# Gather offsets read in place and straight-line sums in a graph network kernel on one core

## The edit

In both score stages the gathers read their row numbers from `arr["src"]` itself. The tile idx, ScalarE's copies into it and their semaphores go. In place of the wait for a copy, GpSimd waits from the fifth step on for the score of the step that last used the slot. GpSimd's loops in those stages are written out in Python. In both sums the loops of SyncE, GpSimd, ScalarE, VectorE and TensorE are written out as well; registers get a name for each iteration. Loops of the other engines in graph_scores_and_experts, and SyncE's in attention_scores, stay.

```diff
+def gather_rows(nc, pool, table, got, src, gathered, step):
+    slot = step % SLOTS
+    for k in range(UNIT):
+        at = step * UNIT + k
+        nc.gpsimd.indirect_dma_start(
+            got[:, slot, k, :], None, table,
+            bass.IndirectOffsetOnAxis(ap=src[:, at:at + 1].bitcast(u32), axis=0)).then_inc(gathered[slot], 16)
...
 # attention_scores, GpSimd
-            at = windows_at(marks["sorted"][0]) // SLOTS
-            with pool.Fori(0, at) as t:
-                group(t)
-            second.windows(pool)
-            with pool.Fori(at, steps // SLOTS) as t:
-                group(t)
+            for s in range(steps):
+                if s == windows_at(marks["sorted"][0]):
+                    second.windows(pool)
+                if s >= SLOTS:
+                    pool.wait_ge(stored[s % SLOTS], s // SLOTS * 16 + 16)
+                    pool.wait_ge(scored, s - SLOTS + 3)
+                gather_rows(nc, pool, table, got, arr["src"], gathered, s)
...
 # attention_scores, ScalarE
-                act.wait_ge(scored, s + 1)
-                indices((s + 2) % SLOTS, slice((s + 2) * UNIT, (s + 3) * UNIT))
...
 # graph_scores_and_experts, GpSimd
-            gather_rows(nc, pool, table, got, idx, indexed, pool_aside, gathered, steps)
+            for s in range(steps):
+                if s >= SLOTS:
+                    pool.wait_ge(scored, s - SLOTS + 3)
+                gather_rows(nc, pool, table, got, arr["src"], gathered, s)
...
 # graph_scores_and_experts, ScalarE
-                    act.wait_ge(scored, g * GROUP + (s + 1))
-                    act.sem_inc(act_aside, 1)
-                    indices((s + 2) % SLOTS, bass.ds((g * GROUP + (s + 2)) * UNIT, UNIT))
...
 # attention_sums: sync, gpsimd, scalar, vector, tensor alike
-            with pe.Fori(0, steps // SLOTS) as t:
+            for t in range(steps // SLOTS):
...
 # graph_sums: sync, vector, scalar, gpsimd, tensor alike
-            with pe.Fori(0, steps // DEEP) as t:
+            for t in range(steps // DEEP):
                 for s in range(DEEP):
-                    regs = [pe.alloc_register(f"ev2_place{s}_{k}") for k in range(STEP)]
+                    regs = [pe.alloc_register(f"ev2_place{t}_{s}_{k}") for k in range(STEP)]
                     pe.load(regs, place[0:1, bass.ds(t * (DEEP * STEP) + s * STEP, STEP)])
```

More of the change, by code:

```diff
@@ L787, in attention_scores @@
         got = sb("got", [P, SLOTS, UNIT, 2 * D])
-        idx = sb("idx", [P, SLOTS, UNIT], i32)
         OL = sb("OL", [P, 2, UNIT, P])
@@ L796, in attention_scores @@
         second = EdgeSort(nc, ctx, "s2", CHUNKS2, edges[0], edges[1], sorted_to, consts, [bank], bank[:, 0:512], flip)
-        indexed, hot, turned, turned_sb, queried, scored, multiplied, pool_aside = (
-            sem(n) for n in ("indexed", "hot", "turned", "turned_sb", "queried", "scored", "multiplied",
-                             "pool_aside"))
+        hot, turned, turned_sb, queried, scored, multiplied = (
+            sem(n) for n in ("hot", "turned", "turned_sb", "queried", "scored", "multiplied"))
         stored = [sem(f"stored{i}") for i in range(SLOTS)]
@@ L839, in _ @@
         def _(pool):
[L840 to L848, removed]
-            second.clear(pool)
-            at = windows_at(marks["sorted"][0]) // SLOTS
-            with pool.Fori(0, at) as t:
-                group(t)
-            second.windows(pool)
-            with pool.Fori(at, steps // SLOTS) as t:
-                group(t)
+            second.clear(pool)
+            for s in range(steps):
[5 more added lines that the diff above has]
+                gather_rows(nc, pool, table, got, arr["src"], gathered, s)
         @block.sync
@@ L881, in _ @@
         def _(act):
-            def indices(slot, at):
-                nc.scalar.activation(idx[:, slot, :], arr["src"][:, at], ACT.Copy).then_inc(indexed, 1)
             def turn_copy(half):
                 nc.scalar.activation(OLT[:, half], OT[half][:], ACT.Copy).then_inc(turned_sb, 1)
-            indices(0, slice(0, UNIT))
-            indices(1, slice(UNIT, 2 * UNIT))
             act.wait_ge(turned, 1)
@@ L980, in graph_scores_and_experts @@
         YP = [ctx.enter_context(nc.psum_tensor(f"es2_YP{i}", [P, 512], f32)) for i in range(2)]
-        indexed, hot, turned, turned_sb, queried, scored, copied, pool_aside, act_aside = (
-            sem(n) for n in ("indexed", "hot", "turned", "turned_sb", "queried", "scored", "copied", "pool_aside", "act_aside"))
+        hot, turned, turned_sb, queried, scored, copied = (
+            sem(n) for n in ("hot", "turned", "turned_sb", "queried", "scored", "copied"))
         hid, hid_sb, summed, taken, held = (sem(n) for n in ("hid", "hid_sb", "summed", "taken", "held"))
@@ L1199, in _ @@
         def _(sp):
-            with sp.Fori(0, steps // SLOTS) as t:
+            for t in range(steps // SLOTS):
                 for slot in range(SLOTS):
@@ L1212, in _ @@
             nc.gpsimd.memset(AGG[:], 0.0).then_inc(cleared, 1)
-            with pool.Fori(0, steps // SLOTS) as t:
+            for t in range(steps // SLOTS):
                 for slot in range(SLOTS):
@@ L1224, in _ @@
         def _(act):
-            with act.Fori(0, steps // SLOTS) as t:
+            for t in range(steps // SLOTS):
                 for slot in range(SLOTS):
@@ L1245, in _ @@
             dve.sem_inc(added, CR)
-            with dve.Fori(0, steps // SLOTS) as t:
+            for t in range(steps // SLOTS):
                 for slot in range(SLOTS):
                     half = slot % 2
-                    tiles = load_tiles(dve, f"ev1_dve{slot}", arr, bass.ds(t * SLOTS * UNIT + slot * UNIT, UNIT))
+                    tiles = load_tiles(dve, f"ev1_dve{t}_{slot}", arr, bass.ds(t * SLOTS * UNIT + slot * UNIT, UNIT))
                     for k in range(UNIT):
@@ L1316, in _ @@
         def _(sp):
-            with sp.Fori(0, steps // DEEP) as t:
+            for t in range(steps // DEEP):
                 for s in range(DEEP):
@@ L1336, in _ @@
             dve.sem_inc(summed, DEEP)
-            with dve.Fori(0, steps // DEEP) as t:
+            for t in range(steps // DEEP):
                 for s in range(DEEP):
@@ L1384, in _ @@
             fill(0, 0)
-            with act.Fori(0, steps // DEEP - 1) as t:
+            for t in range(steps // DEEP - 1):
                 group(t, DEEP + 1)
@@ L1390, in _ @@
         def _(pool):
-            with pool.Fori(0, steps // DEEP) as t:
+            for t in range(steps // DEEP):
                 for s in range(DEEP):
```

## What the kernel has to compute

```python
# L0_gnn: graph attention, 100000 edges, 8 heads of 32
k = einsum('nhd,hde->nhe', (h @ Wk.T + bk), rel_att)
v = einsum('nhd,hde->nhe', (h @ Wv.T + bv), rel_msg)
score = einsum('ehd,ehd->eh', q[dst], k[src]) * rel_pri / sqrt_dk
attn = softmax of score over the edges of each dst
agg = segment_sum(v[src] * attn[:, :, None], dst)

# L0_ffn: router on a second graph (131072 edges + loops), then 4 dense experts
e = leaky_relu(a_src[src] + a_dst[dst], 0.2)
alpha = softmax of e over the edges of each dst
agg = segment_sum(h[src] * alpha[:, :, None], dst)     # 4 heads x 4 experts
out = sum over experts of g * (gelu(x @ W1 + b1) @ W2 + b2)
```

## Where the time went without the edit

| | |
|---|---|
| median of 3 runs | 6169.17 us (6167.7 to 6210.46) |
| profiled execution | 6153.78 us, span 6152.0 us |
| busy over the span | PE 74%, PEld 59%, POOL 58%, DVE 53%, ACT 44% |
| L732, 1088 gathers of graph_scores_and_experts | busy 1064.5 us, mean 978 ns |
| L846, 832 gathers of attention_scores | busy 813.3 us, mean 978 ns |
| L1273, PE in attention_sums, 1664 matmuls | mean 438 ns, first and last start 1643.8 and 2206.0 us |
| L1415, PE in graph_sums, 1088 matmuls | first and last start 3970.3 and 4198.9 us |

### Its profile

How to read it: one execution, slowest core, us unless ns; L and a number is a source line. 1 busy time by engine, 2 the same in 40 slices (tenths; PEclk the granted TensorE clock), 3 DMA queues, 4 the chain that set the end, 5 groups by cost and what they waited for, 6 DMA issues and landing times. The chain is left out here.

```text
span 6152.0 us, 102772 instructions
## 1 busy us (share of the span) xinstructions
PE 4578.2 (74%) x26822; PEld 3641.5 (59%) x26823; DVE 3281.2 (53%) x7421; ACT 2718.4 (44%) x7490; POOL 3579.4 (58%) x3847
## 2 busy tenths in 40 slices
PE   5746666664499975888888887353469999999999
PEld 3434444443244444878887786242258888888888
DVE  7658888865666675222222222625735555555554
ACT  6623111110388842323232322252347777777776
POOL 3357777773377754777777776152255555555551
PEclk9967888876699998888888887555579999999999
DMA  3269999987266633222222224155943333333332
GB/s 115 78 201 309 302 300 303 311 281 172 84 192 194 192 111 117 59 59 56 59 56 59 56 58 49 43 155 158 275 110 111 111 111 111 114 108 111 106 110 41
DMA packets 540968, 853.11 MB, mean 139 GB/s; under 512 B 107316, under 2 KB 404422, under 8 KB 540537
## 3 DMA queue, kind: packets, MB, share of 16 engines
q0 software_dynamic: 155200, 394.25, 24.7%
q1 hardware_dynamic: 378264, 428.97, 22.0%
q10 hardware_dynamic: 7200, 26.22, 1.4%
HBM read 623.02 MB, written 232.53 MB: 139 GB/s over the span
## 5 line engine op out<-in xcount | busy, mean ns | idle before, releaser
L732 POOL DMA_INDIRECT es_got<-TAB,es_idx x1088 | 1064.5, 978 | 370.3 <-issue 314.3
L2712 POOL DMA_INDIRECT sx_got<-XN,sx_idx x833 | 804.3, 966 | 384.6 <-issue 362.3
L846 POOL DMA_INDIRECT es_got<-KV,es_idx x832 | 813.3, 978 | 273.7 <-issue 241.2
L2875 ACT ACTIVATE sx_hT<-sx_HP,se_bias,se_scale 128x128 f32<-128x128 f32 x1568 | 627.3, 453 | 435.9 <-PE sx_HP L2968 407.0
L927 PE MATMUL es_QP<-Q,es_OLT 128*128 x1664 | 559.4, 494 | 173.9 <-ACT es_OLT L886 173.9
L2766 DVE TENSOR_TENSOR sx_AGG<-sx_AGG,sx_SUMS 128x256 f32 x833 | 350.6, 421 | 499.0 <-issue 90.9
L1091 DVE COPY feats<-es_got 128x64 f32 (+1 forms) x272 | 54.3, 200 | 1047.0 <-DMA es_got<-TAB,es_idx 964.9
L1273 PE MATMUL ev_SP<-ev_W,ev_OL 128*128 128x264 f32 x1664 | 528.3, 438 | 56.3 <-DVE AGG L1256 23.7
L927 PEld LDWEIGHTS es_QP<-Q,es_OLT 128*128 128x128 f32 x1664 | 387.5, 244 | 296.8 <-issue 232.2
L1122 PE MATMUL es_HP<-es_xT,fe_w 128*128 128x128 f32 x3200 | 506.7, 324 | 19.7 <-DMA es_xT<-XT 19.7
L886 ACT ACTIVATE es_OLT<-es_OT 128x512 f32<-128x512 f32 x209 | 124.8, 597 | 850.5 <-PE es_OT L913 850.5
(11 more groups left out here) (432 smaller groups left out, 9146.2 us busy)
## 6 DMA issues: line engine op xcount, KB each, us to landing
VE<-es_got SPq DMA_DIRECT2D x208, 512.0 KB, 5.3
ev_got<-VE SPq DMA_DIRECT2D x208, 512.0 KB
HOT<-es_OL SPq DMA_DIRECT2D x272, 128.0 KB, 2.0
ev_OL<-HOT SPq DMA_DIRECT2D x68, 512.0 KB, 3.8
YE<-es_y SPq DMA_DIRECT2D x200, 128.0 KB
cb_y<-YE ACTq DMA_DIRECT2D x50, 512.0 KB, 5.3
es_got<-TAB,es_idx POOLq DMA_INDIRECT x1088, 2.4
sx_got<-XN,sx_idx POOLq DMA_INDIRECT x833, 3.1
```

Of the source, the lines that this page charges most:

```text
L732: nc.gpsimd.indirect_dma_start(got[:, slot, k, :], None, table, bass.IndirectOffsetOnAxis(ap=idx[:, slot, k:k + 1].bitcast(u32), axis=0)). ...
L846: nc.gpsimd.indirect_dma_start(got[:, slot, k, :], None, table, bass.IndirectOffsetOnAxis(ap=idx[:, slot, k:k + 1].bitcast(u32), axis=0)). ...
L2712: nc.gpsimd.indirect_dma_start(got[:, j, :], None, table, bass.IndirectOffsetOnAxis(ap=idx[:, parity, j:j + 1].bitcast(u32), axis=0)).then ...
L2875: last = s_.activation(hT[l][:, slot, j, :], HP[l][:, j * P:(j + 1) * P], ACT.Relu, bias=se.bias[l][:, e, j:j + 1], scale=se.scale[l][:, e ...
```

## Forecast, written ahead of the run

The prediction took GpSimd's gathers to bound both score stages and TensorE attention_sums. Gains of 14 + 9 (score stages) + 24 (attention_sums) + 8 (graph_sums) = 55 us took 6169 us to 6114 us, range 6088 to 6155 us.

## Timing with the edit

The kernel now needs 0.71% less time.

Twenty runs of each kernel gave a median of 6142.15 us (6114.89 to 6181.03) against 6176.56 us (6153.38 to 6228.2) before. The ratio is 0.9929, 95% interval 0.9905 to 0.9953. Of 6176.56 us that is 44 us less, interval 29 to 59 us. The ratio compares the runs of the two kernels and isn't the quotient of the medians, which lie 34 us apart; that too is inside the interval. The profiled execution of the changed kernel took 6179.21 us, span 6177.0 us, which is longer than the profiled one of before; both kernels spread over some 65 to 75 us from one execution to the next, so the two traces have to be compared stage by stage.

A forecast was written before the change was run, and what follows sets the result against it.

The forecast's parts named there:

- 52 iterations: attention_sums: TensorE stands 0.46 us per iteration as VectorE goes round its loop; written out, 52 pauses go, 24 us.
- only the turn goes: graph_sums, TensorE: of 1.71 us once an iteration only the 0.47 us over 1.24 goes, 17 times: 8 us.
- The second half of it: graph_sums, TensorE: the register loads stay, 1.24 us to load 16 registers.
- the mis-sized term: Score stages: GpSimd's waits for ScalarE's copies shrink, giving 14 us in the first stage and 9 us in the second.
- The step that failed: Score stages: beyond 0.30 us per wait, about 18 us (second) and 17 us (first) are real waits for copies.
- the usual 0.30 us: Score stages, GpSimd: the same gap before each gather, within a step as between steps, made by neither loop nor copy.
- the score, and not the store: First score stage: VectorE, which also sorts, caused part of the waits; the new wait on the score keeps that part.
- the gathers stay bound by GpSimd: Both score stages: GpSimd issues gathers one after another, 0.95 us each; 1920 gathers keep this cadence after the change.
- Slower fetching of straight-line code: Both sums: 0.4 and 0.5 us lost per step, 117 us added, about 6231 us; slower by over 1% given 0.07.

## Looking back

### Why the forecast held, and which of its terms were mis-sized

The forecast was 55 us less, 6114 us with a range of 6088 to 6155 us; the median came to 6142.15 us, and the gain to 44 us.

**The cause.** The kernel became 44 us faster (29 to 59), and the time comes mainly from attention_sums, where VectorE's hardware loop held back TensorE. Eight kernels were traced: the two of this case and six variants. That stage took 562.2, 562.0, 561.7 and 562.3 us in the four traces with VectorE's loop, and 536.4, 535.7, 536.9 and 536.7 us in the four without: 25.6 us less. It doesn't matter what the other engines do: with that one loop put back into the changed kernel the stage took 561.7 us, and in the kernel before with only that loop and TensorE's loop of graph_sums written out it took 536.9 us. The forecast said so: 52 iterations, each with a pause of 0.46 us of TensorE that VectorE's loop causes, make 24 us. Before, TensorE stood 0.46 us after every 32 matmuls, waiting for the add into AGG; after, 78 matmuls run through in 25.08 us.

**graph_sums.** TensorE's own loop is on the path. Four traces with it gave 228.4 to 228.6 us, four without 217.9 to 218.6 us: 10.3 us less, where the forecast said 8. Its step was that only the turn goes (1.71 against 1.24 us of waiting, once in four steps) and the register loads stay as they are. The second half of it missed: the wait for the loads also fell, from 1.24 to about 1.14 us in each of 68 steps. Over the whole stage the waits put down to issue fell by 13.7 us, and 3.2 us of this came back as busy time of the matmuls; why they take longer wasn't tested. Kernel before, then after:

```profile
L1415 PE MATMUL ev_SUMS<-ev_W,ev_OL 128*128 128x73 bf16 x1088 | 137.1, 240 | 95.8 <-issue 87.8 <-ACT ev_W L1382 8.0
L1380 PE MATMUL ev_SUMS<-ev_W,ev_OL 128*128 128x73 bf16 x1088 | 140.3, 240 | 82.1 <-issue 74.1 <-ACT ev_W L1347 7.4
```

**The score stages: the mis-sized term.** The forecast was 23 us (14 and 9) for waits on ScalarE's copies. Over the eight traces the second score stage took 1405.3 to 1410.6 us with the copies and 1397.3 to 1400.4 us without, means 1407.9 and 1399.3, so 9 us; the first took 1091.3 to 1096.8 and 1086.2 to 1092.9, means 1094.4 and 1089.3, so 5 us. That is 14 us in place of 23. In the first stage the two groups overlap, so its 5 us are less sure than the 9. The step that failed is what the forecast took the waits to be. It counted 18 and 17 us of waiting for copies beyond the usual 0.30 us and let 14 and 9 of them go. In the second stage that excess is one wait near the start, where the copies let GpSimd run only two steps ahead: 13.9 to 15.9 us in the four traces with copies. Without them GpSimd runs four steps ahead and then waits 5.1 to 7.0 us for a score; this gives the 9 us, and the other waits for copies cost nothing. In the first stage most of the excess was one wait of 11.31 us near the end, and it didn't belong to the copies: in the three other traces with copies the wait near that time, of 8.3 to 14.1 us, is for the store of VE, and without copies it is still there, 7.9 to 13.0 us. What went are waits for copies of at most 3 us each. The forecast had expected the score, and not the store, to keep a part of the wait. That the gathers stay bound by GpSimd held, at 0.94 us a gather with 0.30 us before it. In the time of the whole even those 14 us aren't shown: the gathers' change alone measured a ratio of 1.0018 (0.9989 to 1.0048), at most 7 us faster. Where the rest goes stays open; a slower last stage in the kernels without copies (1656.9 to 1666.8 against 1645.1 to 1658.9 us) would be one place.

**The sum.** The four stages give 26 + 10 + 9 + 5 = 50 us by the traces, against a forecast of 24 + 8 + 14 + 9 = 55 and a measured 44 (29 to 59). That the total came so near is in part luck: the sums gave 4 us more than forecast and the score stages 9 us less. The forecast of 6114 us was also placed against a first median of 6169.17 us; 20 runs gave 6176.56 for that kernel.

**Slower fetching of straight-line code**, named as the way to the other side (6231 us), didn't come. The instruction queues moved 4.55 MB in place of 3.67, still 0.2% and 0.1% of the DMA engines, and TensorE's pace in attention_sums is 0.322 us a matmul (25.08 / 78), where it was 0.325 before (10.40 / 32).

**What the forecast left out: the granted clock.** In the profiled pair the changed kernel was 25 us slower, mainly because the output stage behind attention_sums ran at 0.50 for most of its length and took 56 us more. Windows of the same 150 us of that stage, before, then after:

```profile
2230.00:2380.00 150.00, 102.56 (x572) 74.29 (x572) 121.18 (x526) 54.70 (x131) 81.66 (x220) 0.97 0.39 119
```

```profile
2230.00:2380.00 150.00, 131.88 (x429) 93.25 (x428) 90.65 (x396) 45.00 (x99) 60.59 (x165) 0.50 0.29 90
```

Where the clock stays at half, TensorE is busy 132 of 150 us for 429 matmuls; at the higher clock it was busy 103 us for 572, and VectorE, busy 121 us, was the busiest engine. The stretch took 211 to 218 us in three traces, 242 us in one, and 267 to 269 us in four. The change isn't needed for this: the kernel before with 24 matmuls in the pause between the stages had it too (268.5 us), with all its loops. Of the six traces without those matmuls, the three at 267 us were the ones with TensorE's loop of attention_sums written out, and the three at 211 to 218 us those that kept it, which is too few to tell from chance. The times show that the unchanged kernel has both: of 38 executions of the unchanged kernel beside the experiments, 23 took 6140 to 6171 us at a mean granted clock of 0.835 to 0.849, and 15 took 6177 to 6214 us at 0.822 to 0.834. What decides it in an execution stays open; that the changed kernel falls into it more or less often isn't excluded. The Trainium skill, "TensorE: Matmul & The Clock Gate", section "What's actually happening", says that the throttled clock is the default and that activity releases it. The fall to half after the pause of 14 us fits that. That the clock then stayed at half for 287 us (2186.4 to 2473.1 us in the trace of the changed kernel), with TensorE busy 132 of 150 us in the middle, is not what this sentence alone leads one to expect, and in the trace of the kernel before the same pause was followed by 27 us at half. No run here shows what holds the clock down.

### What to carry to other kernels

Look at what the bounding engine waits for where a loop turns: a pause of 0.46 us in every 10.86 us was worth 25.6 us, and writing out a single loop, that of the engine whose result is waited for, brought all of it. The loops of engines that nobody waited for cost nothing here, so their code need not grow. A removed wait is worth only what the next condition on the same buffer leaves of it. So look at the longest waits one by one, at their place in the stage and at how long the buffer stays taken, and not only at their sum and at who released it: 57 waits of 33 us here were one of 15.9 us and 56 of the usual 0.3; and compare traces stage by stage, with the granted clock beside each, before a difference of 1% of the whole is explained.

### What the runs showed of the hardware

- A turn of a hardware loop costs an engine about 0.4 to 0.5 us here, with what register work falls there: 0.74 against 0.35 us between VectorE's steps, and 1.71 against 1.24 us on TensorE. The Trainium skill, "Advanced Engine Details and Errata", section "Control Flow Timing", gives about 108 ns for a compare-and-branch, so by these measured gaps a whole turn took about four times that.
- The gap of 0.30 us before an indirect DMA on GpSimd stands in loops and in straight-line code alike, with the row numbers in a small tile or in the table of chunks; a gather came every 1.25 us in every kernel.
- With the pause of about 14 us behind attention_sums filled by 13.6 us of matmuls, in the kernel before, the clock stayed up to 2217.4 us, was at half for 6.8 us, and fell again at 2237.9 us, while TensorE was at work, for 266 us. In the changed kernel, filled in the same way, that second stretch at half lasted 123 us.
- 16 registers loaded on TensorE took 1.24 us of waiting in the loop and about 1.14 us in straight-line code.
- In the written-out sum a pause of 0.2 to 0.4 us remains once in about 25 us of matmuls, also with only VectorE's loop written out. Its cause wasn't tested.
